# A two-layer graph and feed-forward kernel: the stage behind attention laid out with features on partitions, expert outputs summed in TensorE's accumulator, and GpSimd freed of part of its adds

**Profiler page.** One profiled execution on the slowest core, in us unless ns is written; L12 is line 12 of the kernel. 1 busy time (PEld: TensorE's weight loads), 2 busy tenths in 40 slices (PEclk: granted clock), 3 DMA queues, 4 the chain that ended last, 5 costly groups with the idle time before them and its releaser, 6 DMA issues. The chain is left out here.

```text
span 2433.8 us, 29903 instructions
## 1 busy us (share of the span) xinstructions
PE 2224.4 (91%) x11092; PEld 1139.3 (47%) x11092; DVE 1332.9 (55%) x2334; ACT 1107.8 (46%) x2245; POOL 1291.4 (53%) x472
## 2 busy tenths in 40 slices
PE   7997789999999999999999999887788877899998
PEld 3454444454444444454444544333544443354555
DVE  4222557777777777777676766421766665122232
ACT  0223235566666666666565656643144545211111
POOL 2000126778888888989888898975033335200000
PEclk9998689999999999999999999987678887899998
DMA  7551311110100000000000000001000300344320
GB/s 303 215 206 56 89 43 38 43 28 24 31 19 19 19 19 12 14 7 11 18 11 18 10 18 4 5 1 41 35 18 18 151 0 1 128 147 157 144 65 7
DMA packets 42170, 133.44 MB, mean 55 GB/s; under 512 B 7976, under 2 KB 21448, under 8 KB 34824
## 3 DMA queue, kind: packets, MB, share of 16 engines
q1 hardware_dynamic: 41656, 131.19, 15.8%
q10 hardware_dynamic: 384, 0.52, 0.1%
HBM read 102.26 MB, written 8.98 MB: 46 GB/s over the span
## 5 line engine op out<-in xcount | busy, mean ns | idle before, releaser
L717 DVE TENSOR_REDUCE a_tops<-ap_slot 128x1 f32<-128x512 f32 (+3 forms) x1428 | 894.5, 676 | 428.4 <-PE ap_slot L779 310.8
L655 ACT ACTIVATE a_probs<-ap_score 128x512 f32<-128x512 f32 x1404 | 773.4, 597 | 591.1 <-PE ap_score L799 554.4
L616 POOL TENSOR_TENSOR a_pair_sum<-a_pair_sum,a_probs 128x2048 f32<-128x2048 f32 (+1 forms) x168 | 663.5, 3950 | 29.1 <-ACT a_probs L655 5.9
L799 PE MATMUL ap_score<-a_qst,kst 98*128 98x512 f32 x1404 | 628.6, 455 | 7.6 <-DMA a_qst<-shift_scratch 6.5
L779 PE MATMUL ap_slot<-kst,a_qst 96*128 96x512 f32 (+3 forms) x1568 | 592.0, 403 | 25.1 <-DMA a_qst<-a_q_low 23.9
L611 POOL TENSOR_TENSOR a_pair_sum<-a_probs 128x2048 f32<-128x2048 f32 (+3 forms) x136 | 451.0, 3316 | 215.4 <-ACT a_probs L655 214.6
L799 PEld LDWEIGHTS ap_score<-a_qst,kst 98*128 98x128 f32 x1404 | 269.0, 194 | 361.2 <-issue 317.4
L813 PE MATMUL ap_o<-a_probs,nb 128*32 128x512 f32 (+3 forms) x3520 | 403.3, 531 | 6.7 <-ACT a_probs L655 5.4
L779 PEld LDWEIGHTS ap_slot<-kst,a_qst 96*128 96x128 f32 x1568 | 303.1, 197 | 89.7 <-DVE a_tops L717 29.1
L953 POOL TENSOR_TENSOR p_zprod<-p_zprod 128x1024 f32<-128x1024 f32 (+2 forms) x78 | 121.9, 1563 | 272.5 <-ACT p_zprod L977 268.4
L1574 PE MATMUL mp_near<-moe_adj,z 128*128 128x512 f32 (+1 forms) x364 | 170.0, 585 | 7.7 <-DVE m_rep L1416 7.7
(11 more groups left out here) (192 smaller groups left out, 1688.6 us busy)
## 6 DMA issues: line engine op xcount, KB each, us to landing
g_adj<-adj_main SPq DMA_DIRECT2D x12, 1792.0 KB, 6.8
moe_adj<-adj_main SPq DMA_DIRECT2D x12, 1792.0 KB, 6.8
g_adj<-adj_main SPq DMA_DIRECT2D x12, 1536.0 KB, 6.2
moe_adj<-adj_main SPq DMA_DIRECT2D x12, 1536.0 KB, 6.3
a_qst<-a_q_high SPq DMA_DIRECT2D x184, 64.0 KB, 2.0
a_qst<-a_q_low SPq DMA_DIRECT2D x96, 64.0 KB, 2.0
o_scratch<-a_o_tile SPq DMA_DIRECT2D x24, 256.0 KB, 2.7
p_o_in<-o_scratch SPq DMA_DIRECT2D x6, 1024.0 KB, 4.8
```

What stands on the lines that cost most here:

```text
L616: pool.tensor_tensor(to[:, :, c0:width], to[:, :, c0:width], probs[t % PROBS][:, :, c0:width], ALU.add)\
L655: act.activation(probs[t % PROBS][:, :, j * P:(j + 1) * P], ps_score[k % 3][:].rearrange("p (e s) -> p e s", e=NE), ACT.Exp).then_inc(prob ...
L717: dve.tensor_reduce(to, at, X, ALU.max).then_inc(slot_free, 1)
L799: last = pe.matmul(to, kst[0:ROWS, n, key_tile * P:(key_tile + 1) * P], qst[u % QBUFS][0:ROWS, :, j * P:(j + 1) * P], start=True, stop=Tru ...
```

**Old kernel.**

| what | value |
|---|---|
| time, median of 3 (lowest to highest) | 2449.53 us (2443.78 to 2452.33) |
| the profiled execution's own time, its span | 2435.63 us, 2433.8 us |
| PE busy | 2224.4 us, 91% |
| DVE busy | 1332.9 us, 55% |
| ACT busy | 1107.8 us, 46% |
| POOL busy | 1291.4 us, 53% |
| mean granted TensorE clock | 0.923 |

**Task.**

```python
# layer 2: four heads n of 32 features, four query experts e per head
scores = einsum('bnesd,bntd->bnest', q, k) * d ** 0.5 + causal
qkv = einsum('bnest,bntd->bnesd', softmax(scores), v)
qkv = where(pad, 0, qkv)                      # pad = (sx == 0)
gs = softmax(out @ gate_w.T + gate_b)         # four gates per row and head
mixed = sum over e of out[..., e, :] * gs[..., e]
hn = layernorm(mixed + sx, ln_g, ln_b)        # over the 32 features of a head
hx = relu(fx @ fc1_w.T + fc1_b) @ fc2_w.T + fc2_b     # zero where fx == 0
fout = layernorm(hx + fx, fnorm_g, fnorm_b)
x = x + fout * softmax(fout @ fgate_w.T)      # one factor per head
# layer 3
h = layernorm(x); node = h @ W1               # 16 factors per row
z = einsum('nk,nkf->nf', node, einsum('nc,kcf->nkf', h, W2))
x = x + relu(adj @ z + node @ b)
# layer 4: one of 32 experts per row
```

**Change tried.** The pipeline over blocks stays, in another layout. The inverse sums are now taken by VectorE on the feature layout and multiplied into the outputs at the end of each attention unit, before they are stored. Behind attention, gates are spread from rows to features by TensorE transposes, VectorE weighs the four experts' outputs, and TensorE sums them while it multiplies by a centring matrix (identity less the mean over a head). Variances are products with a mean matrix; inverse roots are Ln and Exp on ScalarE with one table. Feed-forward layers are one 512-wide product per block. Of the sixteen slices of the `W2` product ScalarE scales eight, VectorE scales the other eight and adds them on, and GpSimd adds the eight that remain. The bias of the third layer moves from a product of its own into the accumulator of the last graph layer. The loads of the last graph layer's first operands are issued at the beginning of the stage, not at its end. Loops over blocks are unrolled.

```diff
-            def turn_sums(u):
-                to = slot_at("sums", u)
-                held(l_copied, u + 1)
-                for j in range(units[u][1]):
-                    last = pe.transpose(to[:, j * P:(j + 1) * P], l_tile[:, j * P:(j + 1) * P], w["ident"])
-                last.then_inc(slot_ready, 1)
...
+            def invert_sums(u, part):
+                quarter = slice(part * P, (part + 1) * P)
+                held(l_copied, u + 1)
+                if part < units[u][1]:
+                    dve.reciprocal(l_tile[:, quarter], l_tile[:, quarter]).then_inc(l_inverted, 1)
+
+            def share_outputs(u):
+                width = units[u][1] * P
+                held(o_copied, u + 1)
+                held(l_inverted, sum(nt for _, nt, _ in units[:u + 1]))
+                dve.tensor_tensor(o_tile[u % 2][:, 0:width], o_tile[u % 2][:, 0:width], l_tile[:, 0:width], ALU.mult)\
+                    .then_inc(o_shared, 1)
...
+            def load(b, nt):
+                if b > 1:
+                    held(weighed_ready, QT * (b - 1))
+                for n in range(NH):
+                    sp.dma_start(o_in[b % 2][n * HD:(n + 1) * HD, :, 0:nt * P],
+                                 o_scratch[b, :, n, 0:nt * P].rearrange("(e d) s -> d e s", d=HD)).then_inc(o_landed[b % 2], 16)
+
+            load(0, QT)
+            for mix, ffn, zsum, ahead in steps():
                 if ahead:
-                    b, nt = ahead
-
-                    wait(sp, masked, NH * b)
-                    sp.dma_start(o_in[:, :, 0:nt * P], o_scratch[bass.ds(b, 1), :, :, 0:nt * P].rearrange("o p n s -> (o p) n s"))\
-                        .then_inc(o_landed, 16)
-
-            run(sp, step)
-            prefetch(sp)
+                    load(*ahead)
+                if mix and mix[0] == 0:
+                    prefetch(sp)
...
+            def mask(b, nt):
+                on, cols = o_in[b % 2], slice(0, nt * P)
+                held(o_landed[b % 2], 16 * NH * (b // 2 + 1))
+                if b > 0:
+                    held(masked, b)
+                pool.tensor_scalar(kept[:, cols], sxT[:, b * BLK:b * BLK + nt * P], 0.0, 0.0, ALU.is_equal, ALU.is_equal)\
+                    .then_inc(kept_ready, 1)
+                pool.wait_ge(kept_ready, b + 1)
+                pool.tensor_tensor(on[:, :, cols], on[:, :, cols], kept[:, cols].unsqueeze(1).to_broadcast([P, NE, nt * P]),
+                                   ALU.mult).then_inc(masked, 1)
...
+            def share(b, j):
+                heads = slice(j * NH, (j + 1) * NH)
+                shape = [P, NE, NH, HD]
+                held(gate_ready, b + 1)
+                if QT * b + j > 1:
+                    held(gate_spread, QT * b + j - 1)
+                pool.tensor_tensor(shares[j % 2][:], gate[:, heads, :].rearrange("p n e -> p e n").unsqueeze(3).to_broadcast(shape),
+                                   gsum[:, heads].unsqueeze(1).unsqueeze(3).to_broadcast(shape), ALU.mult).then_inc(shares_ready, 1)
...
+            def sum_z(b, j):
+                link = Links(pool, z_links, 2 * (QT * b + j))
+                terms = zprod[j % 2]
+                held(z_folded, 2 * (QT * b + j + 1))
+                width = NODE_K * D // 4
+                while width > D:
+                    link(pool.tensor_tensor(terms[:, 0:width], terms[:, 0:width], terms[:, width:2 * width], ALU.add))
+                    width //= 2
+                pool.tensor_tensor(z[:, b * QT + j, :], terms[:, 0:D], terms[:, D:2 * D], ALU.add).then_inc(z_summed, 1)
...
+            def scales(b, nt):
+                width = nt * P
+                held(var_ready, b + 1)
+                if b > 0:
+                    held(normed_ready, b)
+                act.activation(scale[:, 0:width], ps_var[:, 0:width], ACT.Ln, bias=w["head_eps"]).then_inc(log_ready, 1)
+                held(log_ready, b + 1)
+                act.activation(scale[:, 0:width], scale[:, 0:width], ACT.Exp, scale=-0.5).then_inc(scale_ready, 1)
...
+                for i in range(4):
+                    k = 4 * half + i
+                    last = act.activation(zprod[j % 2][:, k * D:(k + 1) * D], ps_z[0][:, i * D:(i + 1) * D],
+                                          ACT.Identity, scale=node[b % 2][:, j, k:k + 1])
+                last.then_inc(z_scaled, 1)
...
+            act.preload_act_table_set("natural_log_exp_and_others")
...
+            def weigh(b, j):
+                cols = slice(j * P, (j + 1) * P)
+                held(gate_spread, QT * b + j + 1)
+                if b > 0:
+                    held(centred, b)
+                dve.tensor_tensor(weighed[:, :, cols], ps_gate[:].rearrange("p (e s) -> p e s", e=NE), o_in[b % 2][:, :, cols],
+                                  ALU.mult).then_inc(weighed_ready, 1)
...
+                dve.scalar_tensor_tensor(normed[:, 0:width], ps_cen[:, 0:width], w["ln_g"], scale[:, 0:width],
+                                         ALU.mult, ALU.mult).then_inc(normed_ready, 1)
...
+                held(z_scaled, 8 * b + 2 * j + half + 1)
+                for i in range(4):
+                    k = 4 * half + i
+                    terms = zprod[j % 2][:, k * D:(k + 1) * D]
+                    last = dve.scalar_tensor_tensor(terms, ps_z[1][:, i * D:(i + 1) * D], node[b % 2][:, j, 8 + k:9 + k], terms,
+                                                    ALU.mult, ALU.add)
+                last.then_inc(z_folded, 1)
...
+            def spread_gates(b, j):
+                held(shares_ready, QT * b + j + 1)
+                if QT * b + j > 0:
+                    held(weighed_ready, QT * b + j)
+                for e in range(NE):
+                    last = pe.transpose(ps_gate[:, e * P:(e + 1) * P], shares[j % 2][:, e, :, :].rearrange("p n d -> p (n d)"),
+                                        w["ident"])
+                last.then_inc(gate_spread, 1)
...
+                pe.matmul(ps_cen[:, 0:width], w["centre"], sxT[:, b * BLK:b * BLK + width], start=True, stop=False)
...
+            def centre_mix(b, nt):
+                width = nt * P
+                held(weighed_ready, QT * b + nt)
+                for e in range(NE):
+                    last = pe.matmul(ps_cen[:, 0:width], w["centre"], weighed[:, e, 0:width], start=False, stop=(e == NE - 1))
+                last.then_inc(centred, 1)
...
+                pe.matmul(ps_var[:, 0:width], w["mean"], sq[:, 0:width], start=True, stop=True).then_inc(var_ready, 1)
...
+                pe.matmul(ps_ffn[:, 0:width], w["fc1"], fx[b % 2][:, 0:width], start=True, stop=True).then_inc(fc1_ready, 1)
...
+                    j, half, odd = s // 4, s % 4 // 2, s % 2
+                    q = half + 2 * odd
+                    before = 8 * b + s // 2
+                    if before > 0:
+                        held(z_folded if odd else z_scaled, before)
+                    pe.matmul(ps_z[odd][:], hT[b % 2][:, j * P:(j + 1) * P], w["node_w2"][:, q * 512:(q + 1) * 512],
+                              start=True, stop=True).then_inc(z_ready, 1)
...
-                link(dve.tensor_tensor(x3[:, tiles, :], ps_turn[:, 0:nt * D].rearrange("p (t d) -> p t d", d=D),
-                                       nb[:, rows, :], ALU.add))
-                link(dve.scalar_tensor_tensor(x3[:, tiles, :], x3[:, tiles, :], 0.0, xres[:, rows, :],
-                                              ALU.max, ALU.add))
+                link(dve.scalar_tensor_tensor(x3[:, tiles, :], ps_turn[:, 0:nt * D].rearrange("p (t d) -> p t d", d=D), 0.0,
+                                              xres[:, rows, :], ALU.max, ALU.add))
...
+                            pe.matmul(ps_near[:, 0:nt * P], w["node_b"], nodeT[:, bass.ds(b * BLK, nt * P)],
+                                      start=True, stop=False)
                         ins = pe.matmul(ps_near[:, 0:nt * P], z[:, k, :], adj[:, k, 0:nt * P],
-                                        start=(k == 0), stop=(k == NT - 1))
+                                        start=False, stop=(k == NT - 1))
```

More of the change, by code:

```diff
@@ L589, in _ @@
                         move_shift(which)
-                if u > 0 and t == plan.first[u]:
-                    store(u - 1)
-            store(UNITS - 1)
+                for v in range(u):
+                    if t == plan.last(v) + LAG + 3:
+                        store(v)
+            for v in range(UNITS):
+                if plan.last(v) + LAG + 3 >= TILES:
+                    store(v)
             for stored in o_stored:
@@ L689, in _ @@
             copy_outputs(UNITS - 1)
-            copy_sums(UNITS - 1)
+            for v in range(UNITS):
+                if plan.last(v) + LAG + 1 >= TILES:
+                    copy_sums(v)
         @block.vector
@@ new lines, in share_outputs @@
+            def share_outputs(u):
[4 more added lines that the diff above has]
+                    .then_inc(o_shared, 1)
+            for u in range(2):
+                queries(u, plan.at["query", u])
+            for g in plan.before:
```

(205 more changed lines are left out.)

614 lines of the change are left out of this document (256 added, 358 removed).

**Outcome.** The kernel now needs 2.9% less time.

The kernel after takes 2376.82 us (median of 4, 2372.08 to 2378.01) where the kernel before takes 2448.07 us: 71 us less, ratio 0.9705, 95% interval 0.9683 to 0.9728.

The account below looks back on a forecast made before the run. TensorE was taken to be full in attention and nearly to set the step behind it. From 2449.5 us, 59 off behind attention, 8 off attention and 8 added in the last stage gave 2390 us, 2345 to 2430 in 8 of 10 cases.

Parts of the forecast that it names:

- Direction and size: Whole kernel: 2390 us forecast, from 2449.5; faster given 0.85, within 0.3% 0.05, slower 0.10.
- TensorE's work in a step: Stage behind attention: small products go, wide and centring ones come, leaving TensorE about 7 us less per full block.
- The term for the feed-forward products: Stage behind attention: products and one-row biases go, 10.6 us a block; two 512-wide products come at 1.17 us each.
- Fewer waits should give one or two us more: Stage behind attention: one or two us more off each step, making it about 44 us, 59 less over seven.
- an exchange of reductions for folds: Stage behind attention: VectorE swaps its reductions for 32 small folds; no time of its own given.
- Table loads: Stage behind attention: ScalarE loses them along with half its scalings; no time of their own given.
- Attention, forecast at 8 us less: Attention: turns leaving TensorE save perhaps 15 us, late slots give back some 7; entered in the sum as 8 less.
- The turns of the sums: Attention: 104 turns leave TensorE, at 0.27 us at most each; perhaps 15 us saved.
- The reciprocals: Attention: VectorE gets 104 of 128 columns, about 0.95 us each, 99 us, with a quarter of its time free.
- what they delay: Attention: late slots caused by VectorE's added reciprocals give back some 7 of the 15 us saved.
- its way to a slower time: Small hand-overs behind attention set steps of 54 us, and reciprocals delay attention's maxima: 2480 us; slower given 0.10.
- The last stage, forecast at 8 us more: Last graph layer and experts: the third layer's bias adds seven products, 8 us.

**Why the prediction was right, and where it was off.**

The main cause of the 71 us: behind attention each block's step was set by TensorE's queue, its products and the waits between them, and the layout with features on partitions replaced strings of small products in it by a few 512 columns wide. The waits for VectorE's row-wise work went with it. The stage fell from 407.5 to 303.6 us. With only the two feed-forward layers of the new kernel put back into small products (one of 128 columns and one of a single row for each tile) the kernel took 2433.07 us in place of 2376.82, and the stage 364.5 us: 61 of the 104 us. With only the scaling and adding of the `W2` slices put back (ScalarE all sixteen, GpSimd's tree over sixteen) it took 2418.26 us, and the stage 342: 38 of the 104. The two were not tried together, so that they add up (to 99) is an observation, not a proof. Not tried by themselves were the experts' outputs summed in TensorE's accumulator while centring, the unrolled loops and the earlier loads of the last stage. Of the unrolled loops the trace of before says that in three steady steps of the stage TensorE's idle time, 33 us, was waits for other engines to within 1 us, so there was no room for them on TensorE there.

Point by point:

- *Direction and size*: 2390 us was forecast, 2376.82 came. The direction was earned; the closeness of the number was luck. The stage behind attention gained 104 us where 59 were forecast, and attention lost 31 where it was to gain 8: errors of 45 and 39 us that nearly cancelled.
- *TensorE's work in a step*, forecast as about 7 us less (its terms add to 7.8): right. Busy time in a steady step fell by 8.5 us (43.9 to 35.4). The term for the feed-forward products (10.6 us a block out, 2.3 in, 8.3 net) stood up too: the old shape put back into the new kernel cost 10.3 us a step, though half of that by the clock, and leaving out only the one-row bias products of the kernel before made its step 5.6 us shorter, where their records promised 5.3, and the kernel 36 us faster (2410.28 us).
- *"Fewer waits should give one or two us more"*: this is the step that failed. TensorE's idle time in a steady step fell from 11.0 to 2.1 us, so 8.9 came, as much as from the work. Before, TensorE waited 12.5 us in three steps until VectorE had read the mixed outputs and 7.4 until it had copied the node factors; both waits are gone. The prediction counted VectorE's work as an exchange of reductions for folds, but it fell from 37.0 to 22.3 us a step. That VectorE's shorter queue is what took the waits away was read from the waits and not isolated. So the step came down by 17.4 us (54.9 to 37.5), not by 8 from 52 (a mean of the prediction's that counts the last, shorter blocks too). The start of the stage, up to the first block's products with `W2`, did not shorten: 78.4 us where it had 71.7, 22.4 of them a wait for the first block to be loaded and masked.
- *Table loads* of ScalarE: given no price of their own, and rightly. The kernel before without them took 2439.1 us where the kernel before took 2444.09 beside it, ratio 0.9977 with 1 inside its interval.
- *Attention, forecast at 8 us less*: wrong in sign. It took 1470.3 us in place of 1438.9, and the attention part alone on the kernel before made it 34 us slower (21 to 47). Two terms were mis-sized. The turns of the sums that leave TensorE were put at 15 us; its busy time in the stage fell by 3. The reciprocals were sized rightly (0.95 us forecast, 0.93 measured), but what they delay was put at 7 us: with copies in their place attention took 1446.4 us, 24 less, and the kernel 2354.35, which is 22 us less by the medians and 13 by the ratios. Even so attention was longer than the old one (1432 to 1439 us in three traces), so the turns that left never showed as a gain. That a quarter of VectorE's time was free was no protection: the maxima behind a reciprocal came later, TensorE waited 22.7 us for them where it had waited 0.2, and its idle time in the stage grew by 34 us. The prediction had named this as one part of its way to a slower time, reciprocals that delay the maxima; the other part, a step behind attention set by many small hand-overs, did not come about.
- *The last stage, forecast at 8 us more*: 5.4 us more in these two traces (0.5 to 5.5 over all eight). TensorE's busy time in it grew by 7.4 us, with the seven added products.

The three measured stages that the change touches sum to -103.9 + 31.4 + 5.4 = -67.1 us, beside -71 between the medians. The first graph layer took 9.4 us more in the trace of after, at a lower granted clock from 75 to 125 us (0.86 in place of 1.00). The prediction has no term for it, and whether it belongs to the change is open.

**What to carry to other kernels.**

In a pipeline in which the busiest engine is at 80%, read its busy and its idle time for one step apart, and ask of each wait whether the engine it names will have less to do afterwards: here TensorE's idle time gave 8.9 of a step's 17.4 us, and its own work 8.5, though it was not isolated which change took the waits away. Look for strings of small TensorE products that differ only in which 128 columns they take; one wide product saves their own time and, in this kernel, as much again through the clock. Before moving a long instruction to an engine "with time to spare", look at what stands behind it in that engine's queue: 104 reciprocals of 0.93 us cost 24 us in a stage where VectorE was idle a third of the time.

**What the runs showed of the hardware.**

- TensorE's clock fell to half without any wait. With the feed-forward products in small pieces it was busy throughout from 1911.8 to 1940.5 us, and the granted clock was 1.00 to 1918.8 us, 0.58 to 1924.8 and 0.50 to 0.52 from there on, after products of 128 and of 16 columns. The Trainium skill ("TensorE: Matmul & The Clock Gate", section "What's actually happening") says that the clock has two levels, 1.2 and 2.4 GHz, and that a monitor sets it by how busy the engine has been. The trace agrees on two levels, a granted clock of 0.50 and of 1.00; here an engine that the profile shows as busy throughout was slowed all the same, so that busy share does not foretell the clock. With wide products in the place of the small ones the half clock lasted some 3 us of a step.
- A small VectorE instruction took 3.45 us. In the kernel after, the subtraction of the gates' maxima (64 columns, 226 ns in the median) took 3.39, 3.45 and 0.48 us in the three steady steps, and ended each time about 0.1 us after a masking product of GpSimd that had begun before it. Where no such product ran it took 0.23 us. The view in order of time of the kernel after:

```profile
1892.39 4.50 POOL L981 TENSOR_TENSOR p_o_in<-p_o_in,p_kept 128x2048 f32<-128x2048 f32 x1
...
1893.02 0.23 DVE L1171 TENSOR_TENSOR p_gate<-pp_gate,wp_post 128x64 f32<-128x64 f32 x1 [2.94 <-PE pp_gate L1333]
1893.27 0.22 DVE L1173 TENSOR_REDUCE p_gtop<-p_gate 128x16 f32<-128x64 f32 x1
1893.53 3.45 DVE L1174 TENSOR_TENSOR p_gate<-p_gate,p_gtop 128x64 f32<-128x64 f32 x1
```

  The Trainium skill ("SBUF — State Buffer", section "Who interferes with whom") says that a VectorE instruction with two inputs in SBUF cannot run beside a GpSimd instruction that reads SBUF, and that the second to start waits for the first to end. The trace agrees: the two instructions ahead, one with an input in PSUM and one with a single input, ran at full speed, and the one with two inputs in SBUF ended at 1896.98 us, GpSimd's at 1896.89. ScalarE stood idle 6.3 us ahead of the exponential that needs it. What this costs the kernel was not tried.
- A reciprocal costs VectorE far more per column than a product: 0.93 us for 128 columns, where multiplying 512 columns takes 0.69 and copying 128 takes 0.22 (medians, in attention of the new kernel and of the one with copies).
